# Moving the first stage of a graph kernel into the scattered stores of its edge sort

## The chip, the cores and the metric

The kernel runs on one core of one Trainium2 chip. The metric is the device time of one execution in microseconds; where several executions are timed, the median is given. Engines are named as in the profile: PE (TensorE, its weight loads PEld), DVE (VectorE), ACT (ScalarE), POOL (GpSimd), and SP, which issues most DMAs.

## What is computed

Four graph layers in a row over 3125 nodes of 256 features and 53125 edges, which the kernel first sorts by their destination. Only the head of the first layer and the sort matter here:

```python
h = jnp.maximum(_layernorm(x, axis=-1), 0.0)      # norm "A", then the rows h
xn = _layernorm(h, ln1_g, ln1_b)                  # norm "A2"
q = (xn @ Wq + bq).reshape(n, H, DH)              # the three products of stage A
k = (xn @ Wk + bk).reshape(n, H, DH)
v = (xn @ Wv + bv).reshape(n, H, DH)
ep = ef @ We + be                                 # 64 edge features to 32, made in the sort
scores = jnp.einsum('ehd,ehd->eh', q[dst], k[src] + ep[:, None, :]) * scale
...
```

## The kernel before

Every engine runs its own program, written as functions that are called one after the other (`a_vector`, then `sort_vector`, and so on), with semaphores between the engines. Nothing is scheduled by a planner: the order in a function is the order on its engine. Nodes lie as 125 partitions of 25 (NL) blocks. The 440 (T) tiles of 128 edges are handled in 55 (G) groups of 8 (K) tiles, and the buffers of a group are used again by the group five (J) later.

**Stage A.** SP loads the node rows (3.1 MB), weights and biases, and last the constants. DVE takes 25 statistics (`norm_vector`), ACT makes a square root and 25 rows `h`, DVE takes 25 statistics of those, and then 25 blocks go through a pipeline: ACT scales a block (`normed`), PE turns it, ACT copies it back (`turn_back`), PE multiplies it by the three weight matrices in one product of 768 columns (`product_of`), DVE adds the bias, and SP stores the three results to `q_table`, `k_table` and `v_table`, which are first gathered and read after the sort.

**The sort** then has two loops over the 55 groups. The counting loop (`digits_of_group`, L300, by DVE; L408, by PE) compares destinations with a row of numbers (`m.iota`, in `m.consts`). The placing loop does, for each group g:

- PE: counts (L424), turns the digits (L428), projects the edge features (L433), and looks up places (L440), 8 matmuls each.
- DVE: in `places(g + 1)` digits (L300), sums over the counts (L354 to L359) and ranks with the mask `m.before` (L363), and then in `place_edges(g)` L372 to L379.
- ACT: copies the turned digits (L453), which L440 waits for, then the payload (L455, L458); L455 waits until the stores of the group five back are done.
- POOL: copies positions (L468) and issues 8 scattered stores to `sorted_edges` (L487).

L440 of a group waits also for L372 of the group before it, through

```python
            pe.wait_ge(s.turned_read, g + 1)
            pe.wait_ge(s.placed, g + 1)
            pe.wait_ge(s.look_read, g)
```

and L300 of group g + 1 comes behind `place_edges(g - 1)` on DVE. The sort ends when the last store has landed (`s.sent_all`).

Of the kernel before, what the change touches and what calls it, by code (L numbers as in the profile page):

```python
# [24 lines left out]
P = 128  # L25
# [5 lines left out]
K = 8  # L31
J = 5
# [106 lines left out]
def place_memory(nc, ctx, stop=None):  # L139
# [19 lines left out]
    m.zeros = m.sums[:, SUMS - SL * H1:SUMS]  # L159
# [21 lines left out]

    m.goes_on, m.has_next, m.at_start = (m.flags[0:NS, i, :] for i in range(3))
# [24 lines left out]
def place_sort(m):  # L207
# [41 lines left out]
    assert at <= SUMS  # L249
    s.inputs = m.sem("sort_inputs")  # L250
# [32 lines left out]
def sort_sync(m, io, sp):  # L283

    s = m.s
    with sp.Fori(0, IT) as it:
        for j in range(J):
            g = it * J + j
            sp.wait_ge(s.row_free, g + 1)
            sp.dma_start(s.dst_row[:, j, :], io["dst_row"][0:1, bass.ds(g * K * P, K * P)].to_broadcast([P, K * P])  # L290
                         ).then_inc(s.row_in[j], 16)
            sp.wait_ge(s.ef_free, g + 1)
            sp.dma_start(s.ef[0:ED + 1, j, :], io["efT"][:, bass.ds(g * K * P, K * P)]).then_inc(s.ef_in[j], 16)


def digits_of_group(m, dve, g, j, signal):

    s = m.s
    for one, digit, width in ((s.one_hi, s.hi, HI), (s.one_lo, s.lo, NL)):
        dve.tensor_tensor(one[:, j], m.iota[:, 0:width].unsqueeze(1).to_broadcast([P, K, width]),  # L300
                          digit[:, bass.ds(g * K, K)].unsqueeze(2).to_broadcast([P, K, width]),
                          ALU.is_equal).then_inc(signal, 1)


def sort_vector(m, dve, step):
    s = m.s
    dve.sem_inc(s.row_free, J)
    dve.wait_ge(s.inputs, 80)
# [34 lines left out]
    def places(it, j):  # L343

        g = it * J + j
        dve.wait_ge(s.digits_free, G + g + 1)
        digits_of_group(m, dve, g, j, s.digits)
        step.mark(dve.tensor_copy(s.dst_now[:, j, :], m.fields[:, bass.ds(g * K, K), 1]))
# [19 lines left out]
    def place_edges(it, j):  # L368

        g = it * J + j  # L370
# [23 lines left out]
def sort_tensor(m, pe):  # L394
# [3 lines left out]
    pe.wait_ge(s.inputs, 80)  # L398
# [700 lines left out]
SYNC_MARKS = ([("inputs", 16 * 6), ("zeros", 32), ("B weights", 48), ("C weights", 32), ("D weights", 64),  # L1099
# [8 lines left out]
def place_nodes(m):  # L1108
# [23 lines left out]
    n.qkv_bias = m.w2[0:NP, 0:3, :].rearrange("p a d -> p (a d)")  # L1132
# [1521 lines left out]
```

## Time and profile before

| what | us |
|---|---|
| median of 3 runs (5405.95 to 5412.4) | 5407.18 |
| the profiled execution's own time | 5407.09 |
| its span, first to last instruction | 5405.2 |
| PE busy, share of the span | 3649.8 (68%) |
| DVE busy | 3560.5 (66%) |
| POOL busy | 2978.0 (55%) |
| ACT busy | 2317.7 (43%) |

The table is of the whole span. Stage A and the sort end at 840.56 us; no instruction behind them is changed. In the profile, a row of the timeline is one instruction or a merged run of equal ones: its start, its time, and in brackets how long its engine was idle before it and what ended that.

### The profile page before, as it was taken

To read this page: it belongs to the slowest core of one execution; us is meant where nothing else is said; L and a number is where in the kernel's file an instruction comes from. 1 tells how busy PE (TensorE), PEld (TensorE's weight loads), DVE (VectorE), ACT (ScalarE), POOL (GpSimd) and SP (SyncE) were. 2 spreads that over 40 slices of the span, in tenths; PEclk is the share of its full clock that TensorE was granted. 3 is DMA by queue.
4 is the path that set the end of the run, shared out by engine and by line. 5 is a ranking of instruction groups with operands and counts; after the bars stand their busy time and mean duration, and the time that the engine had idled before them with its cause. 6 is when DMAs were issued, how large, how long until landed. Compare 5 with 4: busy or idle time off the path is not lost.

```text
span 5405.2 us, 82202 instructions
## 1 busy us (share of the span) xinstructions
PE 3649.8 (68%) x20638; PEld 3323.9 (61%) x20638; DVE 3560.5 (66%) x8189; ACT 2317.7 (43%) x5545; POOL 2978.0 (55%) x3142
## 2 busy tenths in 40 slices
PE   5798862666526565950788834578885888758887
PEld 3798761545415554740777724477874887758786
DVE  3865542777786555126688847478884788848887
ACT  3011112444324332541666620466654666456664
POOL 0177774777737773000777700177763777547773
PEclk9555556888758777985677766777776777767777
DMA  3233217777513332003666520266653666445663
GB/s 101 74 96 89 85 49 121 227 224 225 159 38 105 105 105 76 0 6 80 151 147 149 143 50 1 58 149 148 145 131 88 145 149 146 100 122 145 148 146 87
DMA packets 716945, 609.76 MB, mean 113 GB/s; under 512 B 471192, under 2 KB 611851, under 8 KB 715760
## 3 DMA queue, kind: packets, MB, share of 16 engines
q0 software_dynamic: 140800, 357.94, 24.4%
q1 hardware_dynamic: 575841, 248.42, 19.5%
q8 instruction: 111, 1.82, 0.1%
q14 instruction: 193, 1.58, 0.1%
HBM read 563.62 MB, written 42.34 MB: 112 GB/s over the span
## 4 chain that ended last, share of the span: by engine, by line
POOL 26%; PE 25%; DVE 17%; issue 15%; ACT 9%; DMA 3%; SPq 2%; DVEq 2%; ACTq 0%; POOLq 0%; PEldq 0%
POOL sb_rows L522 14%; PE bank_low L1994 11%; POOL sorted_edges L487 8%; DVE sb_sums L2093 5%; ACT sb_sel L1926 4%; PE bank_low L1264 3%; POOL sb_rows L1879 3%; PE bank_high L1978 2%; ACT sb_sel L1929 2%; PE bank_high L1535 2%; ACT sb_sums L1937 1%; PE bank_low L1546 1%; PE bank_high L1994 1%; POOL sb_h L1879 1%; PE bank_high L1264 1%
## 5 line engine op out<-in xcount | busy, mean ns | idle before, releaser
L1879 POOL DMA_INDIRECT sb_rows<-row_table,sb_src_i x1120 | 1058.9, 945 | 1371.9 <-DMA dst_table<-sb_w 1031.8
L1978 PE MATMUL bank_high<-sb_sums 128*128 128x4 f32 x3520 | 548.0, 282 | 246.9 <-DMA sb_sums<-dst_table 244.8
L1879 POOL DMA_INDIRECT sb_h<-row_table,sb_src_i x640 | 605.4, 946 | 195.1 <-issue 188.7
L1978 PEld LDWEIGHTS bank_high<-sb_sums 128*128 128x128 f32 x3520 | 529.4, 233 | 254.3 <-issue 230.4
L2093 DVE TENSOR_TENSOR sb_sums<-sb_sums,bank_low 128x256 f32 x1320 | 555.1, 421 | 190.5 <-PE bank_low L1994 73.5
L1994 PE MATMUL bank_low<-sb_sel,sb_rows 128*128 128x128 f32 x3360 | 600.5, 356 | 98.4 <-ACT sb_sel L1929 73.6
L1994 PEld LDWEIGHTS bank_low<-sb_sel,sb_rows 128*128 128x128 f32 x3360 | 574.2, 267 | 101.7 <-ACT sb_sel L1929 70.4
L1926 ACT ACTIVATE sb_sel<-sb_w 128x128 f32<-128x128 f32 x1760 | 555.3, 386 | 0.0
L522 POOL DMA_INDIRECT sb_rows<-v_table,sb_src_i x440 | 434.4, 987 | 213.0 <-issue 132.8
L522 POOL DMA_INDIRECT sb_rows<-k_table,sb_src_i x440 | 416.1, 946 | 193.9 <-issue 131.0
L487 POOL DMA_INDIRECT sorted_edges<-sb_sums x440 | 447.2, 1016 | 126.5 <-issue 117.2
L1937 ACT ACTIVATE sb_sums<-sb_sums,sb_cols 128x512 f32<-128x512 bf16 x440 | 314.5, 715 | 457.1 <-DMA sb_sums<-loc_rows 450.1
L1994 PE MATMUL bank_low<-sb_sel,sb_h 128*128 128x128 f32 x1920 | 346.9, 359 | 62.3 <-ACT sb_sel L1929 39.1
L1994 PEld LDWEIGHTS bank_low<-sb_sel,sb_h 128*128 128x128 f32 x1920 | 331.9, 270 | 64.0 <-ACT sb_sel L1929 40.2
L2081 DVE TENSOR_TENSOR sb_rows<-sb_rows,bank_low 128x1024 f32<-128x1024 f32 x280 | 332.3, 1213 | 1.9 <-DVE sb_sums L2198 0.2
L1938 ACT ACTIVATE sb_sums<-sb_sums 128x512 f32<-128x512 f32 x440 | 277.6, 631 | 14.0
L1929 ACT ACTIVATE sb_sel<-sb_sel 128x512 f32<-128x512 f32 x440 | 277.1, 630 | 13.9
L1049 PE MATMUL bank_low<-sb_sums,sb_rows 128*128 128x128 f32 x1056 | 192.0, 363 | 122.7 <-DVE sb_sums L1001 122.3
L1049 PEld LDWEIGHTS bank_low<-sb_sums,sb_rows 128*128 128x128 f32 x1056 | 183.4, 273 | 131.3 <-DVE sb_sums L1001 131.1
L1952 ACT ACTIVATE bank_high<-sb_sums 100x128 f32<-100x128 f32 x76 | 21.4, 281 | 532.9 <-DVE sb_sums L2147 532.9
L433 PE MATMUL bank_high<-sb_sums,sb_rows 65*128 65x32 f32 x880 | 197.3, 400 | 77.0 <-ACT sb_sums L458 77.0
L433 PEld LDWEIGHTS bank_high<-sb_sums,sb_rows 65*128 65x128 f32 x880 | 192.5, 331 | 83.5 <-issue 83.5
(403 smaller groups left out, 7486.8 us busy)
## 6 DMA issues: line engine op xcount, KB each, us to landing
sb_sums<-q_table SPq DMA_DIRECT2D x440, 128.0 KB
sb_sums<-loc_rows SPq DMA_DIRECT2D x440, 128.0 KB
sb_rows<-in_dst_row SPq DMA_DIRECT2D x55, 512.0 KB, 3.8
sb_sums<-dst_table SPq DMA_DIRECT2D x1760, 2.0 KB
sb_edge<-run_flags SPq DMA_DIRECT2D x272, 84.0 KB
sb_rows<-row_table,sb_src_i POOLq DMA_INDIRECT x1120
sb_rows<-in_efT SPq DMA_DIRECT2D x55, 260.0 KB
row_table<-sb_h SPq DMA_DIRECT2D x4, 2843.8 KB
```

Of the source, the lines that this page charges most:

```text
L433: last = pe.matmul(m.banks[4][:, k * DH0:(k + 1) * DH0], s.ef[0:ED + 1, j, k * P:(k + 1) * P], s.weights[0:ED + 1, :], start=True, stop=True)
L487: pool.indirect_dma_start(out=m.sorted[:, :], out_offset=bass.IndirectOffsetOnAxis(ap=s.pos_now[:, j, k:k + 1], axis=0), in_=s.payload[:, ...
L522: pool.indirect_dma_start(out=m.rows[:, j * K + k, 0:width], out_offset=None, in_=table[:, :], in_offset=bass.IndirectOffsetOnAxis(ap=m.sr ...
L1049: last = pe.matmul(m.banks[b][:, (2 * i + f) * P:(2 * i + f + 1) * P], m.rows[:, j * K + k, f * P:(f + 1) * P], a.sel[j][:, k, :], start=T ...
L1879: pool.indirect_dma_start(out=ring_rows(m, t, 1)[:, 0, :], out_offset=None, in_=m.row_table[:, :], in_offset=bass.IndirectOffsetOnAxis(ap= ...
L1926: last = act.activation(m.sel[:, at + k, :], a.iota, ACT.Abs, scale=-1.0, bias=a.loc[:, t:t + 1])
L1929: act.activation(sel, sel, ACT.Relu, scale=-1.0, bias=1.0).then_inc(f.on_chosen, 1)
L1937: step(act.activation(out, f.loc_row[:, g % 2, :], ACT.Abs, scale=-1.0, bias=m.n.cols[:, 16:17]))
L1978: last = pe.matmul(f.reached[:, g * KF + k - CHUNKS[c][0], :], f.turned[:, g % 3, k, :], f.window[:, g % J, k, :], start=True, stop=True)
L1994: last = pe.matmul(f.products[q % 4][:, (2 * i + half) * P:(2 * i + half + 1) * P], row[:, half * P:(half + 1) * P], m.sel[:, t % RING, :] ...
L2081: dve.tensor_tensor(rows, rows, edges.unsqueeze(3).to_broadcast([P, KF, H1, D // H1]), ALU.mult).then_inc(f.on_weighed, 1)
L2093: dve.tensor_tensor(w, w, bank, ALU.add).then_inc(f.on_added, 1)
```

## The change

Stage A has no stretch of its own any more. `a_vector`, `a_tensor` and `a_scalar` are no longer called; their work is issued from inside the placing loop, whose `Fori` loops are written out over the 55 groups on SP, DVE, PE and ACT. The constants and the sort's inputs are loaded first. Statistics for norm A stand in groups 0 to 2 on DVE, its factors in group 4; ACT makes its square root in group 3 and the rows `h` in groups 5 and 6; norm A2 follows in groups 8 to 12 and at 11. Block l is scaled and turned in group 13 + l*8//5 (13 to 51), multiplied and added a group later, and stored seven groups later on SP's count. The row of numbers and the mask are copied into PSUM bank 5 (`s.iota`, `s.before`), and L300 and L363 read them there. Products go to banks 6 and 7, turned blocks to bank 0. Zeros and statistics move to `m.flags`.

```diff
-    m.zeros = m.sums[:, SUMS - SL * H1:SUMS]
...
+    m.zeros = m.flags[:, 0, 0:D]
...
+    s.iota, s.before = (m.banks[5][:, i * P:(i + 1) * P] for i in range(2))
...
+    for g in range(G):
+        it, j = divmod(g, J)
+        sp.wait_ge(s.row_free, g + 1)
+        sp.dma_start(s.dst_row[:, j, :], io["dst_row"][0:1, g * K * P:(g + 1) * K * P].to_broadcast([P, K * P])
+                     ).then_inc(s.row_in[j], 16)
+        sp.wait_ge(s.ef_free, g + 1)
+        sp.dma_start(s.ef[0:ED + 1, j, :], io["efT"][:, g * K * P:(g + 1) * K * P]).then_inc(s.ef_in[j], 16)
+        for l in blocks_at(g - 7):
+            a_store(m, sp, l)
+    for l in range(NL):
+        if block_at(l) + 7 >= G:
+            a_store(m, sp, l)
+    for k in range(J):
+        sp.wait_ge(m.n.stored[k], 48 * NL // J)
...
+    dve.sem_inc(m.n.out_read.sem, J)
+    m.n.vector.reach("zeros", dve.memset(m.zeros, 0.0))
+    dve.wait_ge(s.inputs, 96)
+    step.mark(dve.tensor_copy(s.iota, m.iota))
+    step.mark(dve.tensor_copy(s.before, m.before))
...
-                m.before, ALU.is_equal, ALU.mult, accum_out=s.rank[:, j, k:k + 1])
+                s.before, ALU.is_equal, ALU.mult, accum_out=s.rank[:, j, k:k + 1])
...
+    places(0)
+    for g in range(G):
+        if g + 1 < G:
+            places(g + 1)
+        place_edges(g)
+        norms_in_sort(m, dve, step, g)
+        for l in blocks_at(g - 1):
+            a_add(m, dve, l)
...
+        for l in blocks_at(g - 1):
+            a_multiply(m, pe, l)
+        for l in blocks_at(g):
+            a_turn(m, pe, l)
...
+        if g == 3:
+            norm_scalar(m, act, "A", False)
+        if g == 5:
+            n.vector.wait(act, "A norm")
+            a_rows(m, act, 0, 13)
+        if g == 6:
+            a_rows(m, act, 13, NL)
+            n.scalar.n += 1
+        if g == 11:
+            norm_scalar(m, act, "A2", False)
+        if g == BLOCK0:
+            n.vector.wait(act, "A2 norm")
+        for l in blocks_at(g):
+            a_normed(m, act, l)
+        act.wait_ge(s.turned, g + 1)
+        act.activation(s.hi_t[0:HI, j, :], turned[0:HI, :], ACT.Copy).then_inc(s.turned_read, 1)
+        for l in blocks_at(g - 1):
+            a_turn_back(m, act, l)
...
+BLOCK0 = 13
+
+
+def block_at(l):
+    return BLOCK0 + l * 8 // 5
+
+
+def blocks_at(g):
+    return [l for l in range(NL) if block_at(l) == g]
...
+    sp.dma_start(m.consts[:, :, :], io["consts"]).then_inc(m.s.inputs, 16)
+    sort_inputs(m, io, sp)
...
+def a_turn(m, pe, l):
+    n = m.n
+    done(pe, n.z_in, "A", l)
+    for f in range(2):
+        last = pe.transpose(m.banks[0][:, f * P:f * P + NP], n.a_z[l % 2][:, f * P:(f + 1) * P], m.ident[0:NP, 0:NP])
+    last.then_inc(n.turned.sem, 1)
+def a_multiply(m, pe, l):
+    n = m.n
+    done(pe, n.lhs_in, "A", l)
+    pe.wait_ge(n.out_read.sem, n.out_read.base["A"] + l)
+    for bank, first, end in ((m.banks[6], 0, 2 * D), (m.banks[7], 2 * D, 3 * D)):
+        for f in range(2):
+            last = pe.matmul(bank[0:NP, 0:end - first], n.a_lhs[l % 2][:, f, :], n.qkv[:, f, first:end],
+                             start=f == 0, stop=f == 1)
+    last.then_inc(n.out_ready.sem, 1)
+def a_normed(m, act, l):
+    n = m.n
+    act.wait_ge(n.turned.sem, n.turned.base["A"] + l - 1)
+    act.activation(n.a_z[l % 2], m.h[0:NP, l, :], ACT.Identity, bias=n.nb[:, l:l + 1], scale=n.rs[:, l:l + 1]
+                   ).then_inc(n.z_in.sem, 1)
+def a_turn_back(m, act, l):
+    n = m.n
+    done(act, n.turned, "A", l)
+    act.wait_ge(n.out_ready.sem, n.out_ready.base["A"] + l - 1)
+    for f in range(2):
+        last = act.activation(n.a_lhs[l % 2][:, f, :], m.banks[0][:, f * P:f * P + NP], ACT.Identity,
+                              bias=n.b1[:, f:f + 1], scale=n.g1[:, f:f + 1])
+    last.then_inc(n.lhs_in.sem, 1)
+def a_add(m, dve, l):
+    n = m.n
+    done(dve, n.out_ready, "A", l)
+    if l >= 3:
+        dve.wait_ge(n.stored[(l - 3) % J], 48 * ((l - 3) // J + 1))
+    out = n.a_out[l % 3]
+    dve.tensor_tensor(out[:, 0:2 * D], m.banks[6][0:NP, :], n.qkv_bias[:, 0:2 * D], ALU.add)
+    dve.tensor_tensor(out[:, 2 * D:3 * D], m.banks[7][0:NP, 0:D], n.qkv_bias[:, 2 * D:3 * D], ALU.add
+                      ).then_inc(n.out_read.sem, 1)
...
+def norms_in_sort(m, dve, step, g):
+    for stage, rows, begin in (("A", m.x, 0), ("A2", m.h, 8)):
+        if g == begin:
+            if stage == "A":
+                m.n.sync.wait(dve, "inputs")
+            else:
+                m.n.scalar.wait(dve, "A rows")
+        if begin <= g < begin + 3:
+            for l in range(10 * (g - begin), min(NL, 10 * (g - begin) + 10)):
+                norm_stats(m, dve, step, rows, l)
+        if g == begin + 2:
+            norm_variance(m, dve, step, stage)
+        if g == begin + 4:
+            norm_factors(m, dve, step, stage)
 
...
-            a_vector(m, dve, step)
...
-            a_tensor(m, pe)
...
-            a_scalar(m, act)
```

PE, the placing loop, one group and the head of the next, before (`sb_sums` and `sb_sel` hold digits, places and inputs of the sort, `sb_rows` the edge features):

```order
L424 MATMUL bank_low<-sb_sums 126x25 x8
L428 MATMUL bank_low<-sb_sums 126x128 x8
L430 ISA
L433 MATMUL bank_high<-sb_sums,sb_rows 128x32 x8
L436 REGISTER_ALU
L440 MATMUL bank_low<-sb_sums,sb_sel 128x25 x8
L420 ISA
L424 MATMUL bank_low<-sb_sums 126x25 x8
L428 MATMUL bank_low<-sb_sums 126x128 x8
```

and in the changed kernel, groups 14 and, behind its product, 15:

```order
L437 MATMUL bank_low<-sb_sums 126x25 x8
L442 MATMUL bank_low<-sb_sums 126x128 x8
L448 MATMUL bank_high<-sb_sums,sb_rows 128x32 x8
L456 MATMUL bank_low<-sb_sums,sb_sel 128x25 x8
L1435 MATMUL bank_high<-sb_w 125x512 x2
L1435 MATMUL bank_high<-sb_w 125x256 x2
L1424 MATMUL bank_low<-sb_consts,sb_w 128x125 x2
L437 MATMUL bank_low<-sb_sums 126x25 x8
L442 MATMUL bank_low<-sb_sums 126x128 x8
L448 MATMUL bank_high<-sb_sums,sb_rows 128x32 x8
```

The product of a block (4 matmuls, L1435) and the turning of the next (2, L1424) now stand between L456 of one group (L440 before) and L437 of the next (L424 before).

ACT, the placing loop, before, from the copy of the turned digits on:

```order
L453 ACTIVATE sb_sel<-bank_low 126x1024
L454 REGISTER_ALU
L455 ISA
L455 ACTIVATE sb_sums<-sb_edge 128x8x4
L457 REGISTER_ALU
L458 ACTIVATE sb_sums<-bank_high 128x8x32
```

and in the changed kernel from group 3 (`sb_flags` holds the norms' numbers, `sb_x` the node rows):

```order
L1357 ACT_TABLE_LOAD
L1357 ACTIVATE sb_flags<-sb_flags 125x25
L486 ACTIVATE sb_sel<-bank_low 126x1024
L491 ACTIVATE sb_sums<-sb_edge 128x8x4
L493 ACTIVATE sb_sums<-bank_high 128x8x32
L486 ACTIVATE sb_sel<-bank_low 126x1024
L491 ACTIVATE sb_sums<-sb_edge 128x8x4
L493 ACTIVATE sb_sums<-bank_high 128x8x32
L1475 ACTIVATE sb_h<-sb_x,sb_flags 125x256 x13
L486 ACTIVATE sb_sel<-bank_low 126x1024
L491 ACTIVATE sb_sums<-sb_edge 128x8x4
L493 ACTIVATE sb_sums<-bank_high 128x8x32
```

The square root and 13 of the 25 rows `h` now stand ahead of the copy L486 (L453 before) of groups 3 and 5, and both are behind a wait for DVE.

DVE in the changed kernel, from group 1's ranks to group 2's digits:

```order
L374 SCALAR_TENSOR_TENSOR sb_sums<-sb_rows,sb_sums,bank_high 128x128 x8
L383 TENSOR_TENSOR sb_sums<-bank_low,sb_sums 128x200
L386 TENSOR_REDUCE sb_sums<-sb_sums 128x8
L390 TENSOR_TENSOR sb_sums<-sb_sums 128x8
L1320 BN_STATS sb_flags<-sb_x 125x6 x10
L307 TENSOR_TENSOR sb_sums<-bank_high,sb_sums 128x1008
L307 TENSOR_TENSOR sb_sums<-bank_high,sb_sums 128x200
```

Ten statistics now stand between L390 (L379 before) and the next group's digits L307 (L300 before), and the two comparisons take one operand from `bank_high`.

## Rows read from the trace of the kernel before

**Rows 1.** timeline, the first inputs and norms (start us, us, engine, line, out<-in)

```profile
25.58 8.26 DVE L1285 BATCH_NORM_STATS2 sb_edge<-sb_x  x25 [22.49 <-DMA sb_consts<-in_consts]
...
28.17 0.34 SPq L276 DMA_DIRECT2D sb_sums<-in_src_tiles  x1
...
36.17 12.39 ACT L1377 ACTIVATE sb_h<-sb_x,sb_edge  x25 [1.00 <-DVE sb_edge L1298]
```

**Rows 2.** windows: stretch, busy time by engine, PEclk, DMA share, GB/s

```profile
0.00:20.00 20.00, 0.00 (x0) 0.00 (x0) 1.79 (x2) 1.28 (x1) 0.31 (x5) 1.00 0.93 212
...
33.00:34.00 1.00, 0.00 (x0) 0.00 (x0) 0.97 (x5) 0.00 (x0) 0.00 (x0) 1.00 0.02 6
...
500.00:700.00 200.00, 163.14 (x891) 160.14 (x890) 117.09 (x493) 27.03 (x57) 156.50 (x170) 0.50 0.30 88
```

**Rows 3.** timeline, the end of the first stage and the sort's counting loop

```profile
130.27 0.69 DVE L1369 TENSOR_TENSOR sb_rows<-bank_low,sb_w 125x512 f32<-125x512 f32 x1 [1.68 <-PE bank_high L1264]
...
130.88 0.41 DVE L1370 TENSOR_TENSOR sb_rows<-bank_high,sb_w 125x256 f32<-125x256 f32 x1
...
139.39 0.55 DVE L309 CAST sb_edge<-sb_sums 128x440 f32<-128x440 int32 x1
...
144.04 76.86 DVE L300 TENSOR_TENSOR sb_sums<-sb_consts,sb_sums 128x1008 bf16<-128x1008 f32 x110 [0.34 <-DVE sb_sums L320]
```

**Rows 4.** timeline of PE, groups 1 and 2 of the placing loop

```profile
234.79 1.03 PE L424 MATMUL bank_low<-sb_sums 128*126 128x25 bf16 x8
...
240.30 3.58 PE L440 MATMUL bank_low<-sb_sums,sb_sel 126*128 126x25 f32 x16 [0.20 <-DVE sb_sums L372]
...
243.71 1.03 PE L424 MATMUL bank_low<-sb_sums 128*126 128x25 bf16 x8
```

**Rows 5.** timeline of ACT, DVE and POOL beside them

```profile
236.78 1.02 ACT L453 ACTIVATE sb_sel<-bank_low 126x1024 f32<-126x1024 bf16 x1 [4.79 <-PE bank_low L428]
...
240.74 0.17 DVE L379 TENSOR_TENSOR sb_sums<-sb_sums 128x8 int32<-128x8 f32 x1 [0.19 <-DVE sb_sums L375]
...
240.97 1.49 DVE L300 TENSOR_TENSOR sb_sums<-sb_consts,sb_sums 128x1008 bf16<-128x1008 f32 x2
...
251.23 1.14 POOL L487 DMA_INDIRECT sorted_edges<-sb_sums  x1 [0.18 <-POOL sb_sums L468]
```

**Rows 6.** waits from 240 to 840 us (total, times, longest)

```profile
ACT sb_sums L455 <- DMA sorted_edges<-sb_sums: 394.7, 44, 9.9
```

**Rows 7.** instructions by line, POOL, 250 to 783, then 788 to 840 us

```profile
L487 POOL DMA_INDIRECT sorted_edges<-sb_sums x396 | 405.0, 1023 | 113.7 <-issue 105.2 <-POOL sb_sums L468 8.1 <-DVE sb_sums L379 0.5
...
L487 POOL DMA_INDIRECT sorted_edges<-sb_sums x41 | 39.4, 961 | 11.8 <-issue 11.1 <-POOL sb_sums L468 0.7
```

**Rows 8.** timeline of PE, products (L1264) and a later dense burst (L1049)

```profile
61.76 3.77 PE L1264 MATMUL bank_low<-sb_w,sb_rows 128*125 128x512 f32 x4 [0.48 <-ACT sb_rows L1211]
...
130.29 1.88 PE L1264 MATMUL bank_low<-sb_w,sb_rows 128*125 128x512 f32 x4
...
133.09 1.88 PE L1264 MATMUL bank_low<-sb_w,sb_rows 128*125 128x512 f32 x4
...
1823.29 6.45 PE L1049 MATMUL bank_low<-sb_sel,sb_rows 128*128 128x128 f32 x32 [3.66 <-DVE sb_sums L1001]
```

**Rows 9.** windows around that burst, columns as in rows 2

```profile
1828.00:1829.00 1.00, 1.00 (x7) 1.00 (x7) 0.00 (x0) 0.00 (x0) 0.69 (x2) 0.60 0.29 98
...
1832.00:1833.00 1.00, 0.00 (x0) 0.00 (x0) 0.87 (x3) 0.00 (x0) 0.70 (x2) 0.61 0.30 70
```

**Rows 10.** instructions by line, DVE, 300 to 800 us

```profile
L355 DVE TENSOR_TENSOR sb_sums<-sb_sums,bank_low 126x200 f32<-126x200 f32 x46 | 16.7, 362 | 1.6
...
L356 DVE TENSOR_TENSOR sb_sums<-sb_sums 126x200 f32<-126x200 f32 x46 | 17.0, 369 | 1.6
```

**Rows 11.** timeline, the sort's last scattered store and what follows

```profile
838.16 0.96 POOL L487 DMA_INDIRECT sorted_edges<-sb_sums  x1 [0.30 <-issue]
...
840.56 29.95 SPq L564 DMA_DIRECT2D sb_w<-sorted_edges  x11
```

More of the change, by code:

```diff
@@ new lines, in sort_tensor @@
+    m.n.sync.wait(pe, "inputs")
+    for g in range(G):
+        it, j = divmod(g, J)
+        pe.wait_ge(s.digits, 2 * G + 2 * g + 2)
+        if g:
+            pe.wait_ge(s.placed, g)
+        for k in range(K):
+            count = m.banks[1][0:HI, 0:NL * K].rearrange("p (l k) -> p l k", k=K)[:, :, k]
+            last = pe.matmul(count, s.one_hi[:, j, k], s.one_lo[:, j, k], start=True, stop=True)
+        last.then_inc(s.tile_counted, 1)
+        if g:
+            pe.wait_ge(s.turned_read, g)
+        for k in range(K):
+            last = pe.transpose(turned[0:HI, k * P:(k + 1) * P], s.one_hi[:, j, k], s.ident_bf[:, :])
+        last.then_inc(s.turned, 1)
+        pe.wait_ge(s.ef_in[j], 16 * it + 16)
+        if g:
+            pe.wait_ge(s.projected_read, g)
+        for k in range(K):
+            last = pe.matmul(m.banks[4][:, k * DH0:(k + 1) * DH0], s.ef[0:ED + 1, j, k * P:(k + 1) * P],
+                             s.weights[0:ED + 1, :], start=True, stop=True)
+        last.then_inc(s.ef_free, 1)
+        pe.wait_ge(s.turned_read, g + 1)
+        pe.wait_ge(s.placed, g + 1)
+        if g:
+            pe.wait_ge(s.look_read, g)
+        for k in range(K):
+            last = pe.matmul(m.banks[3][:, k * NL:(k + 1) * NL], s.hi_t[0:HI, j, k * P:(k + 1) * P],
+                             s.place[0:HI, j, :, k], start=True, stop=True)
+        last.then_inc(s.digits_free, 1)
+        for l in blocks_at(g - 1):
+            a_multiply(m, pe, l)
+        for l in blocks_at(g):
+            a_turn(m, pe, l)
@@ L1298, in norm_vector, with norm_scalar @@
     n.vector.reach(stage + " norm", dve.scalar_tensor_tensor(n.nb, n.mean, -1.0, n.rs, ALU.mult, ALU.mult))
-def norm_scalar(m, act, stage):
+def norm_vector(m, dve, step, stage, rows):
+    with step.loop(NL // J, J) as it:
+        for k in range(J):
+            norm_stats(m, dve, step, rows, it * J + k)
+    norm_variance(m, dve, step, stage)
+    norm_factors(m, dve, step, stage)
+def norm_scalar(m, act, stage, through=True):
     n = m.n
@@ L1304, in norm_scalar @@
     n.scalar.reach(stage + " deviation", act.activation(n.v[10], n.v[9], ACT.Sqrt))
-    n.vector.wait(act, stage + " norm")
+    if through:
+        n.vector.wait(act, stage + " norm")
 def row(rows, l):
@@ L1342, in a_sync @@
+    sp.dma_start(m.dst_table[N:N + P, :], m.zeros[:, 0:H1]).then_inc(n.sync.sem, 16)
     n.sync.wait(sp, "zeros")
[L1343 to L1350 removed]
@@ L1351, in a_sync, with a_store @@
-    for k in range(J):
-        sp.wait_ge(n.stored[k], 48 * NL // J)
     n.sync.n = 2
-def a_vector(m, dve, step):
+def a_store(m, sp, l):
     n = m.n
-    dve.sem_inc(n.out_read.sem, J)
-    n.vector.reach("zeros", dve.memset(m.zeros, 0.0))
-    n.sync.wait(dve, "inputs")
-    norm_vector(m, dve, step, "A", m.x)
-    n.scalar.wait(dve, "A rows")
-    norm_vector(m, dve, step, "A2", m.h)
-    with dve.Fori(0, NL // J) as it:
-        for k in range(J):
-            l = it * J + k
-            done(dve, n.out_ready, "A", l)
-            dve.wait_ge(n.stored[k], 48 * it)
-            dve.tensor_tensor(n.out[:, k, 0:2 * D], m.banks[k][0:NP, :], n.qkv_bias[:, 0:2 * D], ALU.add)
-            dve.tensor_tensor(n.out[:, k, 2 * D:3 * D], m.banks[J + k % 3][0:NP, 0:D], n.qkv_bias[:, 2 * D:3 * D],
-                              ALU.add).then_inc(n.out_read.sem, 1)
@@ L1374, in a_scalar @@
[L1374 to L1388 removed]
+    done(sp, n.out_read, "A", l)
@@ new lines, in a_add, with a_rows @@
+def a_add(m, dve, l):
[7 more added lines that the diff above has]
+                      ).then_inc(n.out_read.sem, 1)
+def a_rows(m, act, begin, end):
+    n = m.n
+    for l in range(begin, end):
+        act.activation(m.h[0:NP, l, :], m.x[0:NP, l, :], ACT.Relu, bias=n.nb[:, l:l + 1], scale=n.rs[:, l:l + 1]
+                       ).then_inc(n.scalar.sem, 1)
```

129 lines of the change are left out of this document (36 added, 93 removed).

## Prediction

> **What bounds the kernel now.** I read the windows first, then the timeline around each change of stage, then what PE, DVE, ACT and POOL wait for inside the sort. Stage A has the first 139 us to itself: loads until 25.6 us, statistics on DVE, rows on ACT [rows 1], then 25 blocks, one each 2.80 us (130.29 and 133.09 in [rows 8]), until DVE reaches the sort at 139.39. The counting loop is DVE's alone, 110 comparisons in 76.86 us [rows 3]. The placing loop is at first PE's: group 1 starts at 234.79, group 2 at 243.71, so a group takes 8.9 us at a granted clock of 0.50, which is 1.2 GHz [rows 2, 4]. Later it is POOL's: 396 stores in the 533 us from 250 to 783, 10.8 us for a group of eight. Once DVE is done with the sort a store and its gap take (39.4 + 11.8) / 41 = 1.25 us, and a group with its copy of positions 10.2 [rows 7]. ACT shows who is ahead: 44 times it waits for a buffer whose stores have not landed [rows 6]. PE is thus 1.9 us a group faster than POOL, no more, and this is all the room that the moved work has.
>
> I write T for the start of a group's L424. In group 1 (T = 234.79): L440 starts at T + 5.5, held by L372 of DVE, and runs 3.4 until the next T; L453 on ACT ends at T + 3.0; L379 on DVE ends at T + 6.1; then come the digits of the next group but one, 1.5 us [rows 4, 5].
>
> **Start.** The five inputs of the sort went out from 28.17 us and the queues were nearly empty after 33 [rows 1, 2]: 4.9 us for 0.9 MB. The constants, 0.46 MB at the 212 GB/s of the first 20 us [rows 2], add 2.2, and about 1 us passes before the first issue. DVE is free at about 8.0, makes two copies into PSUM (0.4 by my estimate, under the 0.55 us of the larger L309), and starts L309 at 8.4 instead of 139.39: 131.0 us earlier. The node rows and weights come behind these inputs and are there long before the placing loop, about 95 us in. The bound: all the first loads together took 25 us, so at worst 17 us of this are lost.
>
> **Comparisons from PSUM.** L355 reads one operand from PSUM and takes 362 ns, L356 reads both from SBUF and takes 369, same shape [rows 10]. I take 0 for L300 and L363. POOL gets something: its stores take 1023 ns while DVE works and 961 without [rows 7]. The Trainium skill ("SBUF — State Buffer", "Who interferes with whom") says that a DVE instruction with two SBUF inputs contends with a GpSimd instruction that reads SBUF, and one with a single SBUF input does not. The rows agree in size; by the rule the group of stores falls from 10.8 to 10.2 us, and 55 groups save 33 us if POOL stays the bound. In my sum POOL is not the bound, and this is worth nothing.
>
> **Groups 0 to 12.** A statistic takes 8.26 / 25 = 0.33 us [rows 1].
> - Groups with ten statistics on DVE ahead of the next digits: T to T is 6.1 + 3.3 + 1.5 + 0.1 = 11.1 instead of 8.9. Four of them (iterations 0, 1, 8, 9).
> - Groups 3 and 11: ACT's root stands ahead of L453 and waits for the variance, which DVE has at 6.1 + 1.7 (five statistics) + 1.1 = T + 8.9; the 1.1 is my share for the variance of the 2.3 us that lie between the last statistic at 33.84 and the first row at 36.17, the rest being root and factors [rows 1]. With root and L453 done, L440 starts at T + 10.3 instead of 5.5, and the group takes 13.7. The third batch of statistics is hidden under it.
> - Group 5: ACT waits for the factors (T + 6.8), makes 13 rows at 12.39 / 25 = 0.50 us [rows 1], then L453: L440 starts at T + 14.6, the group takes 18.0. The 12 rows of group 6 end 3.2 us after its T, and L453 a microsecond later, before L440 is due: nothing.
>
> From T of group 1 to T of group 13: 4 x 11.1 + 2 x 13.7 + 18.0 + 5 x 8.9 = 134.3 us.
>
> **Groups 13 to 54.** In group 13 ACT waits for the A2 factors of DVE and scales a block ahead of L453: L440 at T + 8.5, group 12.3. Groups 14 to 52, 39 of them, carry 25 products on PE. At full clock a block is 2.80 us. At half clock the 512-column part took 3.77 us instead of 1.88 (61.76 against 130.29 in [rows 8]), so a block is 5.6. The clock in the placing loop is 0.50 throughout, although PE is busy for 163 of 200 us [rows 2]: its short matmuls don't raise it. What a dense burst does is in the later stage: it starts at 1823.29, the clock rises at 1828.8, 5.5 us in, and has fallen again by 1832.6 [rows 8, 9]. A block of 5.6 us is just such a burst, so it runs cold but for its end (0.5 us saved), and the full clock falls on the next L424 to L433. There it saves almost nothing, because L440 still waits for L372 on DVE, which starts its work only behind L424; 0.4 for L424 itself, half of the 0.8 us before its first reader. I take 0.8 for both, as a rise may fail to come: 4.8 us for each block. Sum: 39 x 8.9 + 25 x 4.8 = 467.1. Group 53 adds 8.9.
>
> DVE's two additions (0.69 + 0.41, [rows 3]) end at T + 7.2 and the digits at T + 8.8, under PE's 8.9 to 13.7: free, and the first to bite if PE gets faster. ACT's scaling and copying back fit in its idle time. SP issues 75 more DMAs, three a block, behind the loads of a group five ahead: at about 1 us each they delay no load that is needed within 40 us. With PE as the bound the payload buffers are long free, so ACT's 394.7 us of waiting goes away and PE waits for POOL no more.
>
> **Tail.** After T of group 54: L440 ends at 8.9, positions are taken at 10, the first of 16 stores starts at 10.2, the last one at 10.2 + 10.2 + 8.7 = 29.1, and as now the sort ends 2.4 us after it starts [rows 11]: 31.5.
>
> **Sum.** From T of group 1 to the end: 134.3 + 12.3 + 467.1 + 8.9 + 31.5 = 654.1 us, against 840.56 - 234.79 = 605.8 now. The placing loop is 48.3 longer, the start is 131.0 earlier: 82.7 us. From the profiled execution's own 5407.09 us, which is 0.09 under the median, this gives **5324 us**.
>
> **Rivals.**
> 1. *The sum above*, PE's chain with the clock up for moments: 5324, own range 5305 to 5342. Chance 0.45.
> 2. *The clock stays up through the groups with products.* Then L440 is 1.7, a block 2.8, a group 5.1 + 1.7 + 2.8 = 9.6, and POOL's 10.2 decides from group 12 on. Its first store comes 7.5 us behind T of group 14 (as 251.23 behind 243.71, [rows 4, 5]), at 154.1 after T of group 1; 43 groups x 10.2 and 1.1 give 593.8, 12 us less than now: 5264. For it: 5.6 us in 14 are dense, where now nothing is. Against it: the fall in [rows 9] comes soon after the burst. The Trainium skill ("TensorE: Matmul & The Clock Gate", "HAM oscillation — how this bites in real kernels") tells of kernels whose clock falls back between bursts; the burst at 1823 agrees. Chance 0.2. Something between 1 and 2: 0.09.
> 3. *The clock never rises:* 25 x 0.8 more, 5344. For it: the rise in [rows 9] came as late as my whole block. Chance 0.2.
> 4. *An operand in PSUM costs twice as much*, the other side. The counting loop takes 77 us more (76.86 us for 55 x 1208 elements, 1.16 ns each, [rows 3]); the eight ranks of 128 take 1.2 more, which L372 hands on to L440 in 54 groups, 64 in all: 5324 + 141 = 5465, slower. The sign turns where an element costs 59% more (82.7 / 141). Against it: [rows 10]. Chance 0.04.
> 5. *The start comes late*, by up to 17 us: 5341. Chance 0.02 by itself.
>
> **How the numbers follow.** The point is that of rival 1. From 5260 to 5350 the range holds all but the fourth and the unforeseen. A measurement of this kernel can't tell a change under 0.2% (10.8 us) from none. Faster 0.95, same 0.01, slower 0.04.
>
> **What the new profile would show.** The first cast (L309 before) stands near 8.4 us, and the counting loop is again 77 us long. POOL's stores take about 961 ns each, with idle time between groups in which POOL waits for DVE's positions. T to T: 11.1 in groups with statistics, near 18 once, 8.9 and about 13.7 from 14 on. The granted clock above 0.50 after the products but mostly below 0.7. ACT's wait for stores gone. I am wrong if that wait is still there (POOL bounds, rival 2), if the counting loop is longer (rival 4), or if DVE's T + 5.5 moves because copies from PSUM, stores or statistics are slower than rows of before say.

## The result, and the profile after

The changed kernel takes 5308.73 us (median of 4 runs, 5308.02 to 5313.16), the kernel before 5407.61 (4 runs, 5405.95 to 5412.4): a ratio of 0.9819, 95% interval 0.9805 to 0.9834. It is 1.8% faster. Forecast were 5324, and faster with 0.95. The profiled execution took 5308.27, its span is 5306.4.

**The start.** Timeline, the first 105 us (start, time, engine, line, operation):

```profile
0.73 0.41 SPq L1396 DMA_DIRECT2D sb_consts<-in_consts  x1
...
7.44 0.29 DVE L318 COPY bank_high<-sb_consts 128x128 f32<-128x128 f32 x1 [6.13 <-DMA sb_sums<-in_We]
...
7.84 0.55 DVE L320 CAST sb_edge<-sb_sums 128x440 f32<-128x440 int32 x1
...
12.49 76.39 DVE L307 TENSOR_TENSOR sb_sums<-bank_high,sb_sums 128x1008 bf16<-128x1008 f32 x110 [0.35 <-DVE sb_sums L331]
...
102.85 1.03 PE L437 MATMUL bank_low<-sb_sums 128*126 128x25 bf16 x8
```

The first cast (L320, L309 before) stands at 7.84 us instead of 139.39 [rows 3], and the comparisons follow at once. T, in the prediction the start of a group's L424 (now L437), is 102.85 for group 1 instead of 234.79: 131.9 us earlier.

**PE, a stretch with products.** Timeline of PE, groups 22 and 23:

```profile
335.77 1.00 PE L437 MATMUL bank_low<-sb_sums 128*126 128x25 bf16 x8
336.59 1.09 PE L442 MATMUL bank_low<-sb_sums 128*126 128x128 bf16 x8
337.47 3.57 PE L448 MATMUL bank_high<-sb_sums,sb_rows 65*128 65x32 f32 x16
341.10 3.58 PE L456 MATMUL bank_low<-sb_sums,sb_sel 126*128 126x25 f32 x16
344.51 4.26 PE L1435 MATMUL bank_high<-sb_w 128*125 128x512 f32 x8
...
348.82 0.59 PE L437 MATMUL bank_low<-sb_sums 128*126 128x25 bf16 x8
349.25 0.65 PE L442 MATMUL bank_low<-sb_sums 128*126 128x128 bf16 x8
349.74 1.92 PE L448 MATMUL bank_high<-sb_sums,sb_rows 65*128 65x32 f32 x16
353.75 3.13 PE L456 MATMUL bank_low<-sb_sums,sb_sel 126*128 126x25 f32 x16 [2.08 <-DVE sb_sums L383]
356.71 4.98 PE L1435 MATMUL bank_high<-sb_w 128*125 128x512 f32 x8
```

and the windows (stretch, busy time of PE, PEld, DVE, ACT, POOL, then the granted clock, DMA share, GB/s) of most of groups 14 to 52 and of single microseconds of those rows:

```profile
260.00:690.00 430.00, 378.89 (x2047) 319.99 (x2047) 251.01 (x1036) 85.00 (x185) 298.47 (x340) 0.65 0.34 100
344.00:345.00 1.00, 1.00 (x5) 0.98 (x5) 0.00 (x0) 0.00 (x0) 0.82 (x3) 0.50 0.86 261
347.00:348.00 1.00, 1.00 (x4) 0.52 (x3) 0.00 (x0) 0.00 (x0) 0.96 (x1) 0.79 0.08 18
350.00:351.00 1.00, 1.00 (x11) 1.00 (x10) 0.90 (x4) 1.00 (x2) 0.69 (x2) 1.00 0.00 0
354.00:355.00 1.00, 1.00 (x8) 1.00 (x8) 0.97 (x4) 0.00 (x0) 0.81 (x3) 0.62 0.62 106
```

The product starts at 344.51 on the lower clock; a microsecond at 0.79 is 0.42 us at 0.50 and 0.58 at 1.00, so the clock rose at 347.4, 2.9 us into it. L437, L442 and L448 of the next group run at full speed, in 2.8 us instead of 5.3. Then L456 waits 2.08 us for L383 of DVE and starts at T + 4.93, where the group at the lower clock had it at T + 5.33. Of 2.4 us won, 0.4 are left. In the microsecond from 354, by the same reckoning at 0.62, the clock falls again at 354.2, 6.8 us after its rise and before L456 is through.

Not every block is like this one. Two products in which the clock came up late, in groups 30 and 31, and the microsecond behind the first:

```profile
433.89 5.46 PE L1435 MATMUL bank_high<-sb_w 128*125 128x512 f32 x8
...
447.91 5.46 PE L1435 MATMUL bank_high<-sb_w 128*125 128x512 f32 x8
...
439.00:440.00 1.00, 1.00 (x11) 0.85 (x10) 0.00 (x0) 0.00 (x0) 0.69 (x2) 0.71 0.08 18
```

Here the clock rose at 439.6, 5.7 us after the product's start and behind its end. Over the 25 blocks the rise came 2.7 to 5.9 us after the start, 4.0 on average, and a product took 4.2 to 5.5 us. (The profile's clock records begin at 258.67; a window that reaches further back counts the time before as 1.00, though L448 took the 3.57 us of the lower clock there. So the stretch is read from 260 on.)

**Who waits.** Waits from 100 to 750 us (total, times, longest):

```profile
ACT sb_sel L486 <- PE bank_low L442: 381.0, 49, 11.0
...
POOL sb_sums L503 <- DVE sb_sums L390: 169.4, 27, 107.9
...
PE bank_low L456 <- DVE sb_sums L383: 52.5, 26, 2.2
```

ACT's wait for stores, 394.7 us before [rows 6], is gone: ACT now waits for PE. POOL by line, 245 to 690 us (busy, mean ns of one | idle before):

```profile
L522 POOL DMA_INDIRECT sorted_edges<-sb_sums x314 | 302.8, 964 | 93.0 <-issue 86.7 <-POOL sb_sums L503 4.5 <-ACT sb_sums L493 0.9
L503 POOL TENSOR_TENSOR sb_sums<-sb_sums 128x8 int32<-128x8 int32 x39 | 8.1, 207 | 42.0 <-DVE sb_sums L390 41.7
```

A store takes 964 ns instead of 1023 [rows 7], and POOL waits for positions 41.7 us in 445: PE's chain leads, but by little.

**The end of the sort.** Timeline of POOL; behind each copy of positions (L503) stand eight stores, and behind the last eight a fourth copy, at 726.13, and eight more:

```profile
695.49 0.20 POOL L503 TENSOR_TENSOR sb_sums<-sb_sums 128x8 int32<-128x8 int32 x1 [0.74 <-DVE sb_sums L390]
...
705.69 0.21 POOL L503 TENSOR_TENSOR sb_sums<-sb_sums 128x8 int32<-128x8 int32 x1
...
715.91 0.21 POOL L503 TENSOR_TENSOR sb_sums<-sb_sums 128x8 int32<-128x8 int32 x1
...
735.38 0.96 POOL L522 DMA_INDIRECT sorted_edges<-sb_sums  x1 [0.30 <-issue]
```

The positions of groups 52, 53 and 54 that these copies wait for come from DVE:

```profile
695.24 0.17 DVE L390 TENSOR_TENSOR sb_sums<-sb_sums 128x8 int32<-128x8 f32 x1
...
703.46 0.19 DVE L390 TENSOR_TENSOR sb_sums<-sb_sums 128x8 int32<-128x8 f32 x1
...
707.58 0.17 DVE L390 TENSOR_TENSOR sb_sums<-sb_sums 128x8 int32<-128x8 f32 x1
```

and SP starts behind the last store:

```profile
737.85 29.96 SPq L599 DMA_DIRECT2D sb_w<-sorted_edges  x11
```

T is 690.02 for group 53 and 697.79 for group 54. A copy takes the positions of the group after the one whose stores follow it, so 16 stores stand behind the third. After 695.49 POOL waits for no positions: it is late. The sort ends at 737.85 instead of 840.56 [rows 11], 102.7 us earlier. The rest of the profiled execution took 5308.27 - 737.85 = 4570.4 us, against 5407.09 - 840.56 = 4566.5 before. In the eight experiments below, whose code behind the sort is the same, the same difference lies between 4564.8 and 4569.7, so these 3.9 us are mostly the scatter of single executions (4570.4 itself is the highest of the ten).

### The profile page after: what moved, and what is told of

It reads as the page before. It is cut to its first block, busy times and chain, and to the rows that moved or that the text cites. A ratio compares the mean times of both kernels' runs of the same rounds, so it can differ in the third digit from the quotient of the medians.

```text
span 5306.4 us, 80505 instructions
## 1 busy us (share of the span) xinstructions
PE 3638.6 (69%) x20638; PEld 3288.7 (62%) x20638; DVE 3547.0 (67%) x8191; ACT 2320.3 (44%) x5546; POOL 2951.2 (56%) x3142
## 4 chain that ended last, share of the span: by engine, by line
PE 30%; POOL 20%; DVE 20%; issue 13%; ACT 9%; DMA 3%; SPq 2%; DVEq 2%; ACTq 0%; POOLq 0%; PEldq 0%
POOL sb_rows L557 14%; PE bank_low L2097 10%; DVE sb_sums L2196 4%; ACT sb_sel L2029 3%; POOL sb_rows L1982 3%; PE bank_low L456 3%; POOL sb_h L1982 3%; PE bank_high L2081 2%; PE bank_high L1435 2%; PE bank_low L1303 2%; PE bank_high L1638 2%; ACT sb_sel L2032 2%; DVE sb_sums L374 1%; PE bank_low L1649 1%; ACT sb_sums L2040 1%
## 5 line engine op out<-in xcount | busy, mean ns | idle before, releaser
L557 POOL DMA_INDIRECT sb_rows<-k_table,sb_src_i x440 | 416.0, 946 | 194.2 <-issue 131.0
L522 POOL DMA_INDIRECT sorted_edges<-sb_sums x440 | 424.1, 964 | 129.5 <-issue 121.1
L2032 ACT ACTIVATE sb_sel<-sb_sel 128x512 f32<-128x512 f32 x440 | 277.1, 630 | 13.9
L486 ACT ACTIVATE sb_sel<-bank_low 126x1024 f32<-126x1024 bf16 x55 | 56.2, 1021 | 475.3 <-PE bank_low L442 475.3
L456 PE MATMUL bank_low<-sb_sums,sb_sel 126*128 126x25 f32 x880 | 185.2, 372 | 74.2 <-DVE sb_sums L383 52.5
```

The source lines that it names most:

```text
L522: pool.indirect_dma_start(out=m.sorted[:, :], out_offset=bass.IndirectOffsetOnAxis(ap=s.pos_now[:, j, k:k + 1], axis=0), in_=s.payload[:, ...
L557: pool.indirect_dma_start(out=m.rows[:, j * K + k, 0:width], out_offset=None, in_=table[:, :], in_offset=bass.IndirectOffsetOnAxis(ap=m.sr ...
L2032: act.activation(sel, sel, ACT.Relu, scale=-1.0, bias=1.0).then_inc(f.on_chosen, 1)
```

## Experiments

Times are medians of 4 runs each; the kernel before had 5408.59 beside the first four kernels and 5406.89 beside the last four. Differences "to the changed kernel" are taken to its 5308.73.

**1. The two copies left out, numbers and mask read from SBUF.**

```diff
-    s.iota, s.before = (m.banks[5][:, i * P:(i + 1) * P] for i in range(2))
+    s.iota, s.before = m.iota, m.before
...
-    step.mark(dve.tensor_copy(s.iota, m.iota))
-    step.mark(dve.tensor_copy(s.before, m.before))
```

> The changed kernel with the row of numbers and the mask read from SBUF again (the two copies into PSUM bank 5 left out). Theory A, the placing loop is bound by PE together with the wait of the look-up (L456) for DVE, and POOL has slack on average (its stores need 10.2 us a group, the chain took 445 us for 39 groups, 11.4 each): the stores go back to about 1020 ns each, a group of stores to about 10.7, still under 11.4, so 0 to 10 us slower than the changed kernel (5309 to 5319). Theory B, the stores of POOL set the placing loop: each of 55 groups costs 0.5 us more, 25 to 30 us slower (5334 to 5339).

5317.47 us (5311.12 to 5319.37), ratio to before 0.9834 (0.9818 to 0.9851): 8.7 us above the changed kernel. POOL by line, 95 to 745 us:

```profile
L520 POOL DMA_INDIRECT sorted_edges<-sb_sums x440 | 448.3, 1019 | 127.6 <-issue 119.8 <-POOL sb_sums L501 7.2 <-DVE sb_sums L388 0.6
L501 POOL TENSOR_TENSOR sb_sums<-sb_sums 128x8 int32<-128x8 int32 x56 | 16.0, 285 | 152.0 <-DVE sb_sums L388 151.0
```

The same two lines of the changed kernel have 424.1 and 11.6 us busy, and wait 169.4 for positions: POOL works 28.6 us more and waits 18.4 less. Its slack takes up most of the slower stores, as the first theory has it; the second, which has POOL as the bound, is out. How large the small loss is stays uncertain: the two intervals overlap, and the profiled execution, at 5311.12, is the fastest of its four. The 8.4 us by which the sort ends later are not POOL's either: T is 1.0 us later at group 1, 1.5 at group 14, 7.9 at group 53, 8.75 at group 54. Most of it arises in groups 14 to 52 (451.6 us against 445.2), though PE's wait for DVE is the same (51.4 us against 50.2). What differs is how often the clock rose late: the products took 122.1 us against 119.4, and five groups there took over 13.9 us, against three. Where it rose late a pair of groups took 14.4 and 13.7 us, else 13.1 and 12.7. What decides which of these a block gets was not found. It also differs without this edit: in experiment 8, with the same code in these groups, four took over 13.9 us and the stretch 448.1. So some 3 of the 6.4 us are no more than two executions can differ by, and the rest is not shown to come from the edit.

**2. Only this part in the kernel before** (bank 5, once stage A has ended).

```diff
+    s.iota, s.before = (m.banks[5][:, i * P:(i + 1) * P] for i in range(2))
...
-        dve.tensor_tensor(one[:, j], m.iota[:, 0:width].unsqueeze(1).to_broadcast([P, K, width]),
+        dve.tensor_tensor(one[:, j], s.iota[:, 0:width].unsqueeze(1).to_broadcast([P, K, width]),
...
+    done(dve, m.n.out_read, "A", NL - 1)
+    step.mark(dve.tensor_copy(s.iota, m.iota))
+    step.mark(dve.tensor_copy(s.before, m.before))
...
-                m.before, ALU.is_equal, ALU.mult, accum_out=s.rank[:, j, k:k + 1])
+                s.before, ALU.is_equal, ALU.mult, accum_out=s.rank[:, j, k:k + 1])
```

> The kernel before with this one part of the change: numbers and mask copied into PSUM bank 5 ahead of the sort, behind the last addition of stage A, and read there. There POOL's stores bound the placing loop from about group 14 on. If the second SBUF operand of DVE's comparisons is what slows the stores (the rule on the shared port), stores go from 1023 to about 961 ns and the loop gets some 20 to 28 us shorter: 5380 to 5388. If the slowing has another cause (DVE work of any kind, or the DMAs), the time stays at 5407 within 3 us. If reading PSUM is slower than reading SBUF, the counting loop (76.9 us) gets longer.

5377.46 us (5376.38 to 5378.68), ratio 0.9944 (0.9927 to 0.9961): 31.1 us less than before, a little more than expected. The sort ends at 813.05, 27.5 us earlier. POOL by line, from 230 to 845 us, first in the kernel before,

```profile
L487 POOL DMA_INDIRECT sorted_edges<-sb_sums x440 | 447.2, 1016 | 126.5 <-issue 117.2 <-POOL sb_sums L468 8.8 <-DVE sb_sums L379 0.5
L468 POOL TENSOR_TENSOR sb_sums<-sb_sums 128x8 int32<-128x8 int32 x56 | 15.6, 278 | 248.9 <-DVE sb_sums L379 247.7
```

then here:

```profile
L491 POOL DMA_INDIRECT sorted_edges<-sb_sums x440 | 423.3, 962 | 126.5 <-issue 117.5 <-POOL sb_sums L472 8.9
L472 POOL TENSOR_TENSOR sb_sums<-sb_sums 128x8 int32<-128x8 int32 x56 | 12.0, 215 | 248.8 <-DVE sb_sums L383 247.6
```

The stores save 23.9 us and the copies of positions 3.6, together just the 27.5; POOL's waits and gaps stayed as they were. So where POOL bounds, this small edit is worth 0.6% by itself. The Trainium skill ("SBUF — State Buffer", "Who interferes with whom") has the rule that a DVE instruction with two SBUF inputs contends with a GpSimd instruction that reads SBUF; both lines of POOL agree. The same section infers that a `tensor_tensor` does not hold up the making of descriptors for a transfer that GpSimd issues; here the whole issue of a store fell from 1016 ns to 962, and the measurement decides. Which part of the issue was held up, no run shows.

**3. Each block's product computed twice** (the same values, written twice).

```diff
-    for bank, first, end in ((m.banks[6], 0, 2 * D), (m.banks[7], 2 * D, 3 * D)):
+    for bank, first, end in ((m.banks[6], 0, 2 * D), (m.banks[7], 2 * D, 3 * D)) * 2:
```

> The changed kernel with the four matmuls of every block made twice (the second time over the first, same result). Theory A (PE's chain sets the loop): an extra product costs 25 times between 2.6 us (clock up, as it rises about 3 us into the first) and 5.2 us (clock down), so 65 to 130 us slower; with the clock risen, nearer the low end, about 70 to 90: 5380 to 5400. Theory B (POOL sets the loop): most of it is hidden, under 30 us slower.

5374.66 us (5369.36 to 5379.62), ratio 0.9942 (0.9925 to 0.9959): 65.9 above the changed kernel, at the low end of the 65 to 130 and under the narrower 70 to 90. The sort ends at 803.58, 65.7 later, and groups 14 to 52 took 510.9 us instead of 445.2: 2.63 a block, all of it in PE's chain. Timeline of PE:

```profile
360.31 6.89 PE L1435 MATMUL bank_high<-sb_w 128*125 128x512 f32 x16
...
372.20 2.33 PE L456 MATMUL bank_low<-sb_sums,sb_sel 126*128 126x25 f32 x16 [2.09 <-DVE sb_sums L383]
```

Two products take 6.89 us here, where one took 4.26 to 4.98 in the rows above: the second costs the price of a full-clock block, 2.6 us on average, not 5.2. That PE bounds these groups is shown, and that the second product runs for the most part on the raised clock. The wait for L383 stays 2.09 us.

**4. The product between L448 and the look-up**, with DVE's additions behind the next digits to match.

```diff
         last.then_inc(s.ef_free, 1)
+        for l in blocks_at(g - 1):
+            a_multiply(m, pe, l)
         pe.wait_ge(s.turned_read, g + 1)
...
         last.then_inc(s.digits_free, 1)
-        for l in blocks_at(g - 1):
-            a_multiply(m, pe, l)
...
+        for l in blocks_at(g - 2):
+            a_add(m, dve, l)
         dve.wait_ge(s.tile_counted, g + 1)
...
-        for l in blocks_at(g - 1):
-            a_add(m, dve, l)
```

> The changed kernel with the product of a block moved ahead of the look-up (between L448 and L456), and its addition on DVE moved behind the digits of the next group. PE then computes the product while it would wait for DVE, and the raised clock falls on the look-up and what follows instead of on a wait. Theory A: the 52 us in which L456 waits for DVE go to nearly nothing, the chain of a group falls below POOL's 10.2 us on average, and the kernel gets 25 to 45 us faster: 5264 to 5284. Theory B: POOL sets the loop already, 0 to 5 us faster.

5260.95 us (5260.31 to 5266.41), ratio 0.9732 (0.9715 to 0.9748): 47.8 less than the changed kernel, past the end of what was expected. Timeline of PE:

```profile
326.14 4.75 PE L1435 MATMUL bank_high<-sb_w 128*125 128x512 f32 x8
330.73 1.86 PE L458 MATMUL bank_low<-sb_sums,sb_sel 126*128 126x25 f32 x16
...
335.58 2.85 PE L1435 MATMUL bank_high<-sb_w 128*125 128x512 f32 x8
```

In these rows the look-up (L458 here, L456 in the changed kernel) runs in 1.86 us instead of 3.58, with no wait ahead of it, since DVE finishes while PE multiplies; and in the second of two blocks in a row the product runs in 2.85. Groups 14 to 52 took 377.2 us instead of 445.2. In PE's lines the look-ups of that stretch fell from 128.3 us to 96.7, the products from 119.4 to 98.1, and the wait for DVE from 50.2 to 23.0, while 12.7 of waiting for ACT are new. That 23.0 are left, in 11 waits, was not expected. Now POOL bounds: from 245 us on it waits 0.6 us for positions. Waits from 245 to 640 us:

```profile
ACT sb_sums L491 <- DMA sorted_edges<-sb_sums: 133.7, 24, 9.3
...
PE bank_low L458 <- DVE sb_sums L385: 25.1, 12, 2.1
...
PE bank_high L448 <- ACT sb_sums L493: 12.7, 6, 2.9
...
POOL sb_sums L503 <- DVE sb_sums L392: 0.6, 1, 0.6
```

T of group 54 is 66.6 us earlier, but the sort's end (694.04) only 43.8: the difference is POOL's queue.

**5. ACT's rows, roots and scalings behind its copies.** The whole block of norm work in the placing loop goes from ahead of L486 to the end of the group.

```diff
         act.activation(s.payload[:, j, :, 4:ROW], m.banks[4][:, 0:K * DH0].rearrange("p (k d) -> p k d", k=K),
                        ACT.Copy).then_inc(s.projected_read, 1)
+        if g == 3:
+            norm_scalar(m, act, "A", False)
+        if g == 5:
+            n.vector.wait(act, "A norm")
+            a_rows(m, act, 0, 13)
...
```

> The changed kernel with ACT's work for the norms (roots, the 25 rows h, scaling of a block) moved from ahead of the copy L486 of a group to behind its last payload copy (L493). Theory A: the four long groups get shorter, group 5 from 17.2 to 8.8, groups 3 and 11 from 13.4 to 10.5 (DVE's statistics remain), group 13 from 11.8 to 8.8, together 17 us, and as PE's chain sets the loop all of it shows: 5292. Theory B (POOL sets the loop, these groups only use its slack): 0 to 5 us.

5292.95 us (5289.51 to 5294.5), ratio 0.979 (0.9773 to 0.9806): 15.8 less, expected were 17. Waits of PE from 92 to 240 us, in the changed kernel

```profile
PE bank_low L456 <- ACT sb_sel L486: 17.7, 3, 8.4
PE bank_low L437 <- DVE sb_sums L307: 9.5, 5, 3.2
```

and here:

```profile
PE bank_low L437 <- DVE sb_sums L307: 11.9, 7, 3.2
PE bank_low L456 <- DVE sb_sums L383: 0.3, 1, 0.3
```

The wait for ACT is gone, and the sort ends 16.6 earlier, at 721.26. Group 5 takes 8.8 us instead of 17.2, groups 3 and 11 take 10.2 instead of 13.4, and group 13 takes 9.2 instead of 11.8. So what these groups lost beyond DVE's statistics was the order on ACT.

**6. Experiments 4 and 5 together.**

> The product ahead of the look-up (as in e4) and the norms' work behind the payload (as in e5) together. With the product first POOL sets the loop from about group 20 on, so the 17 us of e5 don't add: only what the long groups still starve POOL of comes back. POOL's floor is its first store at about 121 us, 55 groups of 10.2 and 1.7, which is 684 us against 694 in e4: 8 to 10 us faster than e4, 5251 to 5253. If the two gains were independent it would be 5244.

5253.17 us (5250.94 to 5254.64), ratio 0.9716 (0.97 to 0.9732): 55.6 less than the changed kernel, the fastest version of this study. It is only 7.8 under experiment 4 where edit 5 alone gave 15.8. POOL by line, 100 to 690 us:

```profile
L522 POOL DMA_INDIRECT sorted_edges<-sb_sums x440 | 423.9, 963 | 126.5 <-issue 117.4 <-POOL sb_sums L503 8.6 <-ACT sb_sums L477 0.3
L503 POOL TENSOR_TENSOR sb_sums<-sb_sums 128x8 int32<-128x8 int32 x56 | 12.3, 220 | 119.9 <-DVE sb_sums L392 118.7
```

The 118.7 us are the two waits ahead of the first store, at 120.15. From there POOL is never idle but for its gaps, until the sort ends at 685.05. Shorter chains on the other engines can't shorten this any more; only an earlier first store, or a cheaper one (experiment 7 is the reverse case), can.

**7. Experiment 6 with the numbers in SBUF again** (the edit of experiment 1).

> As e6, but with the numbers and the mask in SBUF. Now POOL is the bound of the placing loop, so the same edit that cost about 9 us in e1 should cost the whole difference of 0.5 us a group: 25 to 30 us slower than e6. If it costs about 9 us again, the loop is not POOL's.

5291.09 us (5287.52 to 5296.14), ratio 0.9784 (0.9768 to 0.98): 37.9 above experiment 6, more than expected. POOL by line, 100 to 720 us:

```profile
L520 POOL DMA_INDIRECT sorted_edges<-sb_sums x438 | 454.7, 1038 | 125.8 <-issue 116.3 <-POOL sb_sums L501 8.7 <-ACT sb_sums L477 0.3
L501 POOL TENSOR_TENSOR sb_sums<-sb_sums 128x8 int32<-128x8 int32 x56 | 18.6, 332 | 120.9 <-DVE sb_sums L390 119.5
```

At 1038 ns the 440 stores would take 456.8 us, 32.9 more, and the copies take 6.3 more: 39.2, against 39.8 by which the sort ends later. I had left the copies out. The same edit costs some 9 us, uncertain by a few, where PE bounds and 37.9 where POOL does.

**8. The old order of loads**: node rows and weights first, then the sort's inputs.

```diff
-    sp.dma_start(m.consts[:, :, :], io["consts"]).then_inc(m.s.inputs, 16)
-    sort_inputs(m, io, sp)
...
     sp.dma_start(n.qkv_bias, io["qkv_bias"][0:1, :].to_broadcast([NP, 3 * D])).then_inc(n.sync.sem, 16)
+    sp.dma_start(m.consts[:, :, :], io["consts"]).then_inc(m.s.inputs, 16)
+    sort_inputs(m, io, sp)
```

> The changed kernel with the loads in the old order: node rows, weights and biases first, then the constants and the inputs of the sort. DVE starts the sort at about 25 to 28 us instead of 7.4, and nothing behind it can hide that: 18 to 21 us slower, 5327 to 5330. If something else than these loads held the start, less.

5328.18 us (5326.2 to 5330.88), ratio 0.9854 (0.9838 to 0.9871): 19.5 above the changed kernel. DVE's timeline:

```profile
28.15 0.29 DVE L318 COPY bank_high<-sb_consts 128x128 f32<-128x128 f32 x1 [26.84 <-DMA sb_sums<-in_We]
```

That is 20.7 us later, and T of group 1 is 20.7 later too. The sort ends 24.0 later; groups 14 to 52, with the same code, took 448.1 us. So of the 131 us that the start gained, some 20 are the order of the loads.

## Why the prediction was right, and where its sizes were off

| term | predicted | measured |
|---|---|---|
| first cast, start to T of group 1 | -131.0 | -131.5, -131.9 |
| T of group 1 to 13 | 134.3 | 130.2 |
| group 13 | 12.3 | 11.8 |
| groups 14 to 52 | 467.1 | 445.2 |
| group 53 | 8.9 | 7.8 |
| T of group 54 to the sort's end | 31.5 | 40.1 |
| group 1 to the end | 654.1 | 635.0 |

The sum was to be 82.7 us under the time before; the sort gave 102.7, the whole execution 98.8. The rival that came true is the first, PE's chain with the clock up for moments.

- **Start and comparisons from PSUM: right.** The constants' load did not delay the inputs. The counting loop costs the same from PSUM (a group 1.39 us, against 76.86 / 55 = 1.40 [rows 3]), which excludes rival 4; experiment 2 shows it alone.
- **Groups 0 to 12: right in kind, 4.1 us too long.** T to T was 10.5 in groups with statistics (11.1 predicted; the terms given for it add up to 11.0), 13.4 (13.7), 17.2 (18.0) and 8.8 (8.9). Experiment 5 shows that ACT's order is the cause of the two larger ones.
- **Who bounds: right, but narrowly.** With stores of 964 ns POOL had 41.7 us of slack in groups 14 to 52. "This is worth nothing" for the numbers in PSUM was a term sized at 0; without them the kernel is 8.7 us slower (experiment 1). Of this 1.5 us arose ahead of group 14 and the larger part in groups whose clock rose later, for a reason that stays open and that may be chance.
- **The block's price was mis-sized: "4.8 us for each block".** A group with neither statistics nor product took 8.78 ahead of group 13, and with that as the base (445.2 - 39 x 8.78) / 25 = 4.1. (The 14 groups without a product in this stretch took 7.75 to 9.11, since the raised clock reaches into them.) I had put the clock's rise at the end of the product, from the one burst of [rows 8, 9]; it came 4.0 us in on average. I had also left the look-up at the lower clock; the 39 look-ups took 128.3 us, 3.3 each instead of 3.58. And the clock stayed up longer: 6.8 us in the rows above, where in [rows 9] it rose at 1828.8 and fell at 1832.2 (0.61 in the microsecond from 1832; "by 1832.6" was read too late). From 258.67 to 690 us it was up for 134 us in all, 5.4 for a block. The mechanism named beside it held: what L437 to L448 win is lost in L456's wait for L372 (now L383), 50.2 us in 24 waits in this stretch, and experiment 4, which takes the wait away from under the raised clock, shortens the stretch by 68 us.
- **The tail was mis-sized: "positions are taken at 10, the first of 16 stores starts at 10.2".** That has POOL idle when the last positions come, and it isn't. The positions of groups 52, 53 and 54 are there at 695.4, 703.7 and 707.8, within 12.4 us: DVE has no more digits and ranks to make ahead of the last. POOL puts eight stores, 10.2 us, between two copies. It takes the third at 715.91, 8.1 us late, and the end moves from 31.5 to 40.1. I summed PE's chain to its end and didn't ask what POOL still had in its queue.
- **Clock staying up (rival 2) and never rising (rival 3): both out.** The first would have held T to T at 9.6 in blocks; they were 12.7 to 14.4. Against the third stands the clock of 0.65. Experiment 6 reaches the bound of rival 2, POOL's 10.2 a group from the first store on, by another way.
- **Late start (rival 5): out** as the kernel is, and sized by experiment 8.

Errors of +22 in groups 14 to 52 and -9 in the tail partly cancelled; the time came 15 us under the forecast. So the number is closer than its two largest terms were.

## What to carry to other kernels

Moved work costs what it adds to the chain of the engine that leads there, so work out that chain for one group with and without it, and then ask of every queue what it still holds when the chain ends. Where dense products lift PE's clock for some microseconds, put behind them the work that only PE holds up, not work that another engine releases: the same product ahead of the look-up instead of behind it was worth 48 us (in groups 14 to 52, 53 us of faster look-ups and products and 14 us less waiting, part of which POOL's queue then kept). When two engines bound within 10% of each other, as PE and POOL here, an edit has one price in one kernel and another in the next (some 9 and 37.9 us for the same two lines), and two edits don't add (7.8 instead of 15.8).

## What the runs showed of the hardware

- In the kernel before, PE was 82% busy with matmuls of 25 to 128 columns and the granted clock stayed at 0.50 [rows 2]. In the changed kernel it rose to 1.00 in each of the 25 blocks, 2.7 to 5.9 us after the start of a product of 768 columns, twice only behind its end, and it fell again before the next product. A second product right behind the first costs 2.6 us instead of over 5.
- POOL's scattered stores take 962 to 964 ns while DVE's comparisons read one operand from PSUM, and 1016 to 1038 while they read both from SBUF; POOL's small copies of positions, 207 to 220 ns, take 278 to 332. The comparisons themselves cost DVE the same either way.
